# The attention mask moves from TensorE to VectorE, with a new order of the steps, and the second query tile's probabilities are divided on VectorE

## What was changed

The mask product on TensorE goes. VectorE adds `mask_add` to the scores and takes the maximum in one fused operation for each head, writing the sum to `prob` in SBUF, where the exponentials read it. A score tile in PSUM is free once the maxima are taken, no longer once the exponentials are. VectorE divides query tile 1, GpSimd query tile 0, and the transposes wait for each by itself. The layer norm statistics use the aggregate operation, the second layer norm's statistics are taken at the end of the step before, the weight maxima are halved and spread, and the weight parts on GpSimd are spread over three steps. The warm-up products at the start change in number.

```diff
-WARM_START, WARM_CONTEXT, WARM_FIRST, WARM_XQ, WARM_GATE = 30, 6, 6, 35, 16
+WARM_START, WARM_FIRST, WARM_XQ, WARM_GATE = 34, 8, 35, 16
...
-        ln_t = sb("ln_t", [P, 4, NT], f32)
-        mean = sb("mean", [P, NT], f32)
+        mean_var_eps = sb("mean_var_eps", [P, NT, 3], f32)
...
+                    pool.tensor_tensor(minus_mean[:, part], mean_var_eps[:, part, 0], minus_one[:, part], ALU.mult).then_inc(s["minus_done"], 1)
+                    pool.wait_ge(s["minus_done"], n - 1)
...
             def divide(t):
 
-                for qt in range(TT):
-                    pool.wait_ge(s["inv_sum_done"], TT * t + qt + 1)
-                    pool.tensor_tensor(prob[:, qt, :, :], prob[:, qt, :, :],
-                                       inv_sum[:, qt * H:(qt + 1) * H].unsqueeze(2).to_broadcast([P, H, M]), ALU.mult) \
-                        .then_inc(s["norm_done"], 1)
+                pool.wait_ge(s["inv_sum_done"], TT * t + 1)
+                pool.tensor_tensor(prob[:, 0, :, :], prob[:, 0, :, :],
+                                   inv_sum[:, 0:H].unsqueeze(2).to_broadcast([P, H, M]), ALU.mult).then_inc(s["norm_done"], 1)
...
-                if u in (5, 6):
-                    weight_parts(u - 5)
+                if u == 5:
+                    weight_high(0)
+                    weight_relative(0)
+                if u == 6:
+                    weight_low(0)
+                    weight_high(1)
+                if u == 7:
+                    weight_relative(1)
+                    weight_low(1)
...
-                        last = act.activation(prob[:, qt, h, :], s_ps[qt][:, h, :], ACT.Exp, bias=neg_max[:, qt, h:h + 1],
+                        last = act.activation(prob[:, qt, h, :], prob[:, qt, h, :], ACT.Exp, bias=neg_max[:, qt, h:h + 1],
...
-                if project and keys_first:
+                for f in between[2:3]:
+                    f()
+                if project and score:
                     exponentials(1, range(H // 2))
                     keys()
                     exponentials(1, range(H // 2, H))
                 elif score:
                     exponentials(1)
-                if project and not keys_first:
+                elif project:
                     keys()
                 if attend and normalise:
                     norm2(u - 1, 1 - first)
                 if project:
-                    if u + 1 < B and u != 1:
+                    if u + 1 < B:
...
-                    for kt in range(KT):
-                        for qt in range(TT):
+                    for qt in range(TT):
+                        if h == 0:
+                            at_least(pe, ("norm_done", "normD_done")[qt], u - 1)
+                        for kt in range(KT):
...
-                    at_least(pe, "norm_done", TT * (u - 1))
...
                 def scores(qt):
 
-                    at_least(pe, "exp_done", TT * (u - 2) + qt + 1)
-                    for a in range(2):
-                        pe.matmul(s_ps[qt][:, 2 * a:2 * a + 2, :], ident_bf[:, :], mask_add[:, bass.ds(u - 1, 1), qt, :].to_broadcast([P, 2, M]),
-                                  start=True, stop=False)
-                    for n, (e, f) in enumerate(PASSES):
-                        for h in range(H):
-                            a, hp = (h % 2) * HD, h // 2
-                            mm = pe.matmul(s_ps[qt][:, place(h), :], qT[e][a:a + HD, hp, qt * P:(qt + 1) * P], kT[f][a:a + HD, hp, :],
-                                           start=False, stop=n == len(PASSES) - 1 and hp == H // 2 - 1)
+                    at_least(pe, "smax_done", 2 * (TT * (u - 2) + qt + 1))
+                    for hp in range(H // 2):
+                        for n, (e, f) in enumerate(PASSES):
+                            for half in range(2):
+                                a = half * HD
+                                mm = pe.matmul(s_ps[qt][:, place(2 * hp + half), :], qT[e][a:a + HD, hp, qt * P:(qt + 1) * P],
+                                               kT[f][a:a + HD, hp, :], start=n == 0, stop=n == len(PASSES) - 1)
                     mm.then_inc(s["s_ready"], 1)
 
                 if score:
                     at_least(pe, "qT_done", u)
                     at_least(pe, "kT_done", u)
-                    at_least(pe, "mask_ready", 2 if attend else 1)
                     scores(0)
                 if score and not attend:
                     context_transposes()
-                    scores(1)
...
-                if score and attend:
+                if score:
...
-            def row_stats(part):
-
-                me, mo, ve, vo = (stats[:, part, k] for k in (1, 4, 2, 5))
-                a, b, c, d = (ln_t[:, k, part] for k in range(4))
-                dve.tensor_tensor(a, me, mo, ALU.add)
-                dve.tensor_tensor(b, me, mo, ALU.subtract)
-                then(dve.tensor_tensor(c, ve, vo, ALU.add))
-                dve.tensor_scalar(mean[:, part], a, 0.5, None, ALU.mult)
-                dve.tensor_scalar(minus_mean[:, part], a, -0.5, None, ALU.mult)
-                dve.tensor_tensor(d, b, b, ALU.mult)
-                then(dve.tensor_scalar(c, c, 1.0 / D, LN_EPS, ALU.mult, ALU.add))
-                dve.scalar_tensor_tensor(var_eps[:, part], d, 0.25, c, ALU.mult, ALU.add).then_inc(s["var_done"], 1)
+            def row_stats(k):
+
+                for j in range(LN_PARTS[k].start, LN_PARTS[k].stop):
+                    dve.bn_aggr(mean_var_eps[:, j, 0:2], stats[:, j, :]).then_inc(s["aggr_done"], 1)
+                dve.wait_ge(s["aggr_done"], LN_PARTS[k].stop)
+                dve.tensor_reduce(var_eps[:, LN_PARTS[k]], mean_var_eps[:, LN_PARTS[k], 1:3], AX.X, ALU.add).then_inc(s["var_done"], 1)
...
                 def row_max_of(qt):
 
                     at_least(dve, "s_ready", TT * (u - 1) + qt + 1)
-                    dve.tensor_reduce(smax[:, qt, 0:2, 0:2], s_ps[qt][:, :, :].rearrange("p (a b) m -> p a b m", a=2), AX.X, ALU.max) \
-                        .then_inc(s["smax_done"], 1)
-                    at_least(dve, "smax_done", TT * (u - 1) + qt + 1)
+                    for hp in range(H // 2):
+                        for half in range(2):
+                            p = place(2 * hp + half)
+                            last_of_pair = dve.tensor_tensor_reduce(
+                                prob[:, qt, p, :], s_ps[qt][:, p, :], mask_add[:, bass.ds(u - 1, 1), qt, :].rearrange("p o m -> p (o m)"),
+                                1.0, LOWEST, ALU.add, ALU.max, smax[:, qt, p // 2, p % 2:p % 2 + 1])
+                        last_of_pair.then_inc(s["smax_done"], 1)
+                    at_least(dve, "smax_done", 2 * (TT * (u - 1) + qt + 1))
...
-                    if last:
+                    if last or qt == 1:
                         at_least(dve, "inv_sum_done", TT * (u - 1) + qt + 1)
                         dve.tensor_tensor(prob[:, qt, :, :], prob[:, qt, :, :], inv_sum[:, cols].unsqueeze(2).to_broadcast([P, H, M]), ALU.mult) \
-                            .then_inc(s["norm_done"], 1)
+                            .then_inc(s["normD_done"], 1)
 
                 if attend:
                     at_least(dve, "pt_ready", H * (u - 1))
                     dve.tensor_copy(flat(probT[:, H - 1, :, :]), pt_ps[1]).then_inc(s["ptD_done"], 1)
-                if score and not attend:
+                if score:
+                    at_least(dve, "mask_ready", 2 if attend else 1)
                     row_max_of(0)
                 if project:
                     low_part(ctxT, slot[1], "ctxT", u + 1)
-                place_for("context")
-                if attend and normalise:
-                    norm2_stats(u - 1, 1 - b)
-                if score and attend:
-                    row_max_of(0)
-                if attend and normalise:
-                    norm2_variance(u - 1, 1 - b)
+                if score:
+                    row_max_of(1)
                 if project:
                     low_part(lnT, slot[0], "lnT", u + 1)
                 place_for("inputs")
                 if score:
-                    row_max_of(1)
                     inverse_sum(0)
                 place_for("sums")
                 if attend:
                     low_part(outT, pv_ps, "outT", u - 1)
-                if project and keys_first:
+                if project:
                     low_part(kT, slot[1], "kT", u + 1)
                 if score:
                     inverse_sum(1)
                 if project:
-                    if not keys_first:
-                        low_part(kT, slot[1], "kT", u + 1)
                     at_least(dve, "q_ready", u + 1)
...
                     if normalise:
                         norm2_max(u - 1)
+                    if not last:
+                        norm2_stats(u, b)
+                        norm2_variance(u, b)
                 place_for("end")
...
-            def weight_max(m):
+            def weight_max(m, half):
 
```

(78 more changed lines are left out.)

## What the kernel has to compute

```python
def act_qdq(x):                       # 16 bit steps, one scale for the whole tensor
    scale = jnp.maximum(jnp.max(jnp.abs(x)) / qmax, 1e-12)
    return jnp.clip(jnp.round(x / scale), -qmax - 1.0, qmax) * scale

def _L0_xattn_ref(x, context, mask, Wq, Wkv, Wo):   # 8 batches, 256 x 256, 4 heads of 64
    q = (x @ Wq).reshape(B, N, H, D).transpose(0, 2, 1, 3)
    kv = (context @ Wkv).reshape(B, M, 2, H, D).transpose(2, 0, 3, 1, 4)
    k, v = (kv[0], kv[1])
    attn = jnp.einsum('bhnd,bhmd->bhnm', q, k) * SCALE
    attn = jnp.where(mask[:, None, :, :], attn, -jnp.inf)
    attn = jax.nn.softmax(attn, axis=-1)
    out = jnp.einsum('bhnm,bhmd->bhnd', attn, v)
    return out.transpose(0, 2, 1, 3).reshape(B, N, C) @ Wo

def _L0_ffn_ref(x, w_gate, w_up, w_down):           # 256 -> 768 -> 256
    x = act_qdq(x)
    up = act_qdq(x @ lpbq_dequant(w_up).T)          # weights: 4 bits, scales of 32
    gate = act_qdq(x @ lpbq_dequant(w_gate).T)
    gate = act_qdq(gate * fixed_qdq_u16(jax.nn.sigmoid(gate)))
    return act_qdq(gate * up) @ lpbq_dequant(w_down).T

x = x + jnp.tanh(g_xattn[0]) * _L0_xattn_ref(_layernorm(x), ctx, mask, Wq, Wkv, Wo)
x = x + jnp.tanh(g_ffn[0]) * _L0_ffn_ref(_layernorm(x), w_gate, w_up, w_down)
```

## Where the time went without the edit

| | before |
|---|---|
| median of 3 runs | 280.98 us (280.54 to 281.22) |
| profiled execution | 282.36 us, span 280.5 us |
| TensorE (PE) busy | 252.8 us, 90% |
| VectorE (DVE) busy | 226.6 us, 81% |
| ScalarE (ACT) busy | 190.2 us, 68% |
| GpSimd (POOL) busy | 113.7 us, 41% |
| granted TensorE clock, mean | 0.976 |

### Its profile

One profiled execution on the slowest core, in us unless ns is written; L12 is line 12 of the kernel. 1 busy time (PEld: TensorE's weight loads), 2 busy tenths in 40 slices (PEclk: granted clock), 3 DMA queues, 4 the chain that ended last, 5 costly groups with the idle time before them and its releaser, 6 DMA issues.

```text
span 280.5 us, 5071 instructions
## 1 busy us (share of the span) xinstructions
PE 252.8 (90%) x1874; PEld 178.3 (64%) x1874; DVE 226.6 (81%) x394; ACT 190.2 (68%) x340; POOL 113.7 (41%) x101
## 2 busy tenths in 40 slices
PE   5896999999999999986999999998985888979995
PEld 5875797969797979575755554443432333658884
DVE  3779798799896776787768554599999899999983
ACT  3455765867989967576256646999999991545730
POOL 4546061617779996102120740699602200001230
PEclk9798999999999999998899999999999999979999
DMA  6894101010100000000500000000000991001675
GB/s 235 247 358 174 41 0 40 0 37 0 37 1 1 1 0 0 0 2 20 207 2 0 0 0 0 4 0 1 0 0 7 200 209 35 0 0 11 76 100 118
DMA packets 10146, 15.18 MB, mean 54 GB/s; under 512 B 912, under 2 KB 6032, under 8 KB 10128
## 3 DMA queue, kind: packets, MB, share of 16 engines
q0 software_dynamic: 1728, 4.72, 10.2%
q1 hardware_dynamic: 7856, 9.44, 10.0%
q10 hardware_dynamic: 544, 0.79, 0.8%
HBM read 8.13 MB, written 3.67 MB: 42 GB/s over the span
## 4 chain that ended last, share of the span: by engine, by line
PE 52%; DVE 20%; ACT 18%; issue 6%; DMA 2%; POOL 1%; ACTq 0%; DVEq 0%
PE pair L653 21%; PE s_ps L653 14%; PE pair L671 4%; ACT xqT L593 4%; PE s_ps L707 3%; PE pair L738 3%; ACT u_sb L582 2%; ACT w_in L597 2%; ACT prob L464 2%; DVE smax L1043 2%; PE pair L643 2%; DMA wkv_sb<-in_L_xattn_Wkv 2%; DVE g_sb L1300 2%; PE s_ps L702 1%; PE pair L725 1%
## 5 line engine op out<-in xcount | busy, mean ns | idle before, releaser
L653 PE MATMUL s_ps<-xqT,w_in 128*128 128x512 f16 (+1 forms) x240 | 54.2, 379 | 1.5 <-ACT u_sb L582 1.4
L653 PEld LDWEIGHTS s_ps<-xqT,w_in 128*128 128x128 f16 (+1 forms) x240 | 22.9, 98 | 29.3 <-issue 3.4
L464 ACT ACTIVATE prob<-s_ps,neg_max 128x256 f32<-128x256 f32 x64 | 29.7, 489 | 5.9 <-DVE neg_max L1047 5.9
L307 POOL TENSOR_TENSOR prob<-prob,inv_sum 128x1024 f32<-128x1024 f32 x14 | 26.5, 1896 | 16.7 <-DVE inv_sum L1052 16.7
L648 PE MATMUL pair<-wdT,ident 128*128 128x512 f16 x116 | 26.2, 379 | 4.1 <-DVE row_max L1300 2.4
L371 POOL TENSOR_SCALAR gq<-g_sb,f_gate,ones 128x1024 int16<-128x1024 f32 x12 | 23.1, 1942 | 13.0 <-DVE f_gate L1243 13.0
L393 POOL DMA_DIRECT2D out_x<-w_in x6 | 5.2, 873 | 49.0 <-DVE w_in L1347 49.0
L648 PEld LDWEIGHTS pair<-wdT,ident 128*128 128x128 f16 x116 | 11.3, 99 | 17.8 <-DVE row_max L1300 3.4
L327 POOL TENSOR_TENSOR w_nat<-w_nat,blk 128x1536 f32<-128x1536 f32 x6 | 16.7, 2792 | 8.7 <-DVE xq L1212 8.5
L1043 DVE TENSOR_REDUCE smax<-s_ps 128x4 f32<-128x1024 f32 x16 | 19.5, 1220 | 0.6 <-PE s_ps L707 0.4
L653 PE MATMUL s_ps<-wdT,u_sb 128*128 128x256 f16 x144 | 17.9, 289 | 2.0 <-DVE u_sb L1340 2.0
(11 more groups left out here) (183 smaller groups left out, 627.1 us busy)
## 6 DMA issues: line engine op xcount, KB each, us to landing
uq<-u_sb POOLq DMA_DIRECT2D x6, 512.0 KB, 9.3
ctx_sb<-in_ctx SPq DMA_DIRECT2D x8, 256.0 KB, 4.0
out_x<-x_all SPq DMA_DIRECT2D x8, 256.0 KB, 3.2
out_x<-w_in POOLq DMA_DIRECT2D x6, 256.0 KB, 4.1
x_all<-in_x SPq DMA_DIRECT2D x1, 1024.0 KB, 10.7
w_nat<-in_L_ffn_w_gate SPq DMA_DIRECT2D x1, 768.0 KB, 12.4
w_nat<-in_L_ffn_w_up SPq DMA_DIRECT2D x1, 768.0 KB, 14.5
w_nat<-in_L_ffn_w_down SPq DMA_DIRECT2D x1, 768.0 KB, 12.7
```

The costliest lines, as they stand in the source:

```text
L307: pool.tensor_tensor(prob[:, qt, :, :], prob[:, qt, :, :], inv_sum[:, qt * H:(qt + 1) * H].unsqueeze(2).to_broadcast([P, H, M]), ALU.mult) \
L464: last = act.activation(prob[:, qt, h, :], s_ps[qt][:, h, :], ACT.Exp, bias=neg_max[:, qt, h:h + 1], scale=SCALE, accum_out=psum_row[:, k: ...
L653: mm = pe.matmul(dst, w, r, start=start and n == 0, stop=n == len(pairs) - 1)
```

## Forecast, written ahead of the run

The prediction took TensorE to set the pace of the steady attention steps before the change and VectorE after it. It summed 281.0 + 5.5 (six steps) - 2 (startup) + 1 (last step) = 285.5 us, range 280.5 to 290.

## Timing with the edit

Run time went up by 2.1%.

The changed kernel takes 286.85 us (median, 286.45 to 288.71) beside 281.10 us (280.54 to 282.58) of the kernel before. The ratio is 1.0209, with a 95% interval of 1.0172 to 1.0247.

The account below looks back on a forecast made before the run.

Parts of the forecast that it names:

- VectorE becomes the limit and TensorE's saved mask products are lost: Steady attention steps: TensorE drops 0.86 us per step but would wait for VectorE, which gets 3.0 us more per step.
- The fused maxima: VectorE in each attention step: eight at an estimated 0.53 us, 4.2 us against 2.4, so 1.8 us more.
- The division: VectorE in each attention step: the division that leaves GpSimd costs it another 1.2 us.
- The startup: Start of the kernel: the chain of small statistics operations is dropped, worth about 2 us.
- The six steps: Attention steps from 27.7 to 111 us: about 89 us with VectorE's waits, about 5.5 us more.
- the last step: Last attention step: two longer row maxima on the path, 1.8 us, less 0.74 us of statistics: about 1 us more.

## Looking back

### Why the prediction came out right, with terms of the wrong size and one missing

The forecast was 285.5 us (280.5 to 290), slower; the kernel takes 286.85 us, against 281.10 before. The main cause is the division of the second query tile on VectorE. With that division alone given back to GpSimd the kernel took 277.15 us, 9.7 us less. Of these, 6.6 us are waits between VectorE and GpSimd: with all of the work kept and GpSimd's weight products held until VectorE's division is done, the kernel took 280.27 us. How the remaining 3.1 us (277.15 to 280.27 us) split isn't shown. The division's own time on VectorE is in them, and in the traces 1.5 us of the difference lie in the last attention step, where both kernels divide on VectorE and the granted clock was 1.00 in the one and 0.93 in the other.

The forecast knew nothing of these waits. The kernel that does all the work it counted, but without the waits, takes 280.27 us, no slower than before (ratio 0.9936 to 1.0003) and just below the forecast's range. So that the kernel is slower, and by about as much as forecast, is in good part luck.

- **VectorE becomes the limit and TensorE's saved mask products are lost.** Right in kind. The mask products were 0.86 us of a step that took 13.4 us at its shortest. In the changed kernel the six middle steps (a step is one batch's turn in the attention pipeline) took 87.4 us in place of 83.1, with VectorE busy 82.6 us of them and TensorE 78.7. Without the waits, GpSimd's products held, they took 83.0 us, so the 0.86 us a step is lost even then, but no more than that. With the division back on GpSimd they took 79.6 us, and two of the six were TensorE end to end at 12.55 us.
- **The fused maxima, forecast at 0.53 us each, 1.8 us more per step.** Mis-sized. A fused maximum is the addition of the mask with the maximum, one for each head. Four in a row take 1.41 us in the chain with their reads, where the single maximum took 1.17 us: 0.24 us per tile, 0.5 us per step. They start 0.34 us apart though each is shown with 0.42 us; the forecast added the 0.08 us read and issue to a duration that already overlaps its neighbour. Over six steps it charged about 8 us too much.
- **The division, forecast at 1.2 us more per step.** Mis-sized the other way. It took 1.23 us in three steps, but 2.63, 2.99, 2.79 and 3.35 us in the four where GpSimd was at a weight product, 6.8 us in all. The last three ended 1.08 to 1.09 us after the product did (82.06 and 80.97 us, for one). The forecast had no term for this, though the trace of before shows it. There a GpSimd division and a VectorE operation on four numbers from SBUF stand so in the timeline:

```profile
22.33 1.89 POOL L307 TENSOR_TENSOR prob<-prob,inv_sum 128x1024 f32<-128x1024 f32 x1 [2.25 <-DVE inv_sum L1052]
22.49 1.76 DVE L975 TENSOR_SCALAR mean<-ln_t 128x4 f32<-128x4 f32 x1
```

The small operation ended 0.03 us after the GpSimd one (24.25 and 24.22 us). The same line ran four times: a second time beside a GpSimd division, from 36.30 us, it took 1.75 us and again ended 0.03 us after it; the other two took 0.17 us.
- **The startup, forecast at 2 us less.** It came to 3.8 us less: the first transposes of step 2 start at 23.7 us instead of 27.5. How much of it is the order and the statistics isn't shown, as the granted clock over the start was 0.91 before and 1.00 after. In the traced execution with the division back on GpSimd it was 0.93, and there step 2 begins at 25.0 us.
- **The six steps, forecast at 5.5 us more, and the last step at 1 us more.** They came to 4.3 and 3.7 us. In the steps a term too large, the maxima, and a missing one, the waits, nearly cancelled. The last long division (109.0 to 112.4 us) falls on the boundary of the two. With the division back on GpSimd the last stretch, from the first transposes of the last attention step to the first global maximum, took 21.5 us against 21.4 before, so the longer maxima there, less the statistics taken earlier, come to 0.1 us and not to 1. Of the 3.7 us, about 1.6 are products that took longer while the granted clock was 0.66, from 122 to 127 us, a term that the forecast didn't have either.
- **Mask or division.** The four combinations in the new order:

| | divided by GpSimd | divided by VectorE |
|---|---|---|
| mask on TensorE | 278.49 us | 283.91 us |
| mask on VectorE | 277.15 us | 286.85 us |

The division costs 5.4 us in the upper row and 9.7 us in the lower. The mask's move gives 1.3 us in the left column and costs 2.9 us in the right one; in each column the intervals of the ratios overlap (0.9828 to 0.9932 and 0.9885 to 0.9955; 1.0070 to 1.0206 and 1.0172 to 1.0247), so neither is clear of the noise by itself. The 4.3 us between the two rows suggest that a part of the loss is the two together on one engine. About 1.6 us of it may be the clock: in the traces its mean over the last stretch was 0.93 in the changed kernel and 1.00 in the other three of the table. How it splits further wasn't tried. The new order itself, with its statistics, weight work and warm-up, is a gain, 278.49 us against 280.97.

The Trainium skill, "SBUF — State Buffer", section "SBUF: two separate sides", states the exclusion of VectorE operations with two SBUF inputs and GpSimd operations that read SBUF. By that rule the four long divisions are blocked ones, and the run with the products held agrees: a mean of 1,225 ns over the nine.

### What to carry to other kernels

Before an operation with both inputs in SBUF is moved from GpSimd to VectorE, look at what GpSimd will be running at that moment: the cost is the operation plus what is left of GpSimd's instruction. If the move is made all the same, one wait that holds GpSimd's long, uncritical instructions behind the critical VectorE one can bring most of it back, here 6.6 us of 9.7. A tiny VectorE operation with a duration of microseconds in the trace of before, which ends with a GpSimd one beside it, is a sign of such blocking and should be read, not taken as its price.

### What the runs showed of the hardware

The fused addition with maximum, one input in PSUM and one in SBUF, kept its time throughout, as the changed kernel's line shows (duration ns min/median/max):

```profile
L1053 DVE CUSTOM_DVE_ANT_0 prob<-s_ps,mask_add x64: 411/419/425, 15.9 to 119.5; 128x256 f32<-128x256 f32 x64
```

Back to back they start 0.34 us apart, accumulator read included. GpSimd's products did not stretch them: with the division back on GpSimd, four of them ran from 81.41 us on, beside a weight product of GpSimd from 80.84 to 83.62 us, and took 0.42 us each. The blocking of the division works both ways: the product that came second in step 5 took 3.64 us instead of 2.78, and the mean of these products in the changed kernel is 3,096 ns against 2,792 before.
